# Moving head diagonals and convolution taps on ScalarE, and making the expert tile lists and the last scatters at other places

### What is the reference?

```
x = x + mlstm(group_norm(x))           # 8 heads of 32, inner width 256
t = x as tokens
t = t + causal_attend(layer_norm(t))   # softmax over the 4 batches, causal
t = t + moe(layer_norm(t))             # 8 experts, top 2, 128 -> 512 -> 128

mlstm:  x_m, z = up(xs);  x_act = silu(conv4(x_m));  q, k from x_act, v from x_m
        D = exp(lc_i - lc_j + ig_j - m), lower triangle;  C = (q k^T) * D
        h = (C / norm) v, normalized per head;  out = ((h + skip*x_act) * silu(z)) @ W_down
attend: Q = tanh(H @ fc_w + fc_b);  e = Q . score_w;  C[t] = sum_{s<=t} softmax(e)[s] H[s]
moe:    y_e = gelu(xe @ W1[e] + b1[e]) @ W2[e] + b2[e];  out = sum of the top 2, weighted
```

### What does the change do?

The same instructions are issued, but for one weave product, its copy and two warm products, and in another order.

- ScalarE: `q_diagonal(t, 1)` leaves the end of step t-1 (for t = 0 the place ahead of step 0) and stands in step t behind `attn_turned(t-2)`, ahead of `exps(t, 3)`. `first_tap(t+3)` leaves the end of step t and stands behind `exps(t+1, 1)` of the next.
- The first list is made from blocks 0 to 5 (SEEN = 5). `tiles_left` is cut into four functions of 4 (5 for the second list), 5, 6 (4) and 6 instructions; `count(0)` and `ends(0)` stand ahead of `places_out(5)`, `rows(0)` and `start(0)` behind `places_out(6)`. SyncE's first loads no longer wait for block 6's scatters, which are waited for before round 2.
- TensorE has `rows_turn(7)` and `logits(7)` ahead of `list_firsts`, then two warm products and `counts(7)`. `list_firsts` also weaves the first list's experts, into `packs0`, which round 0 uses.
- The second list is made inside round 0: the four parts on VectorE at u = 1 to 4, `list_rest` on TensorE after `hidden(0, 6)`, with a wait for the fifth sum, and on VectorE at u = 7; `result(0, 6)` waits for it.
- GpSimd: `scatter(7, (0,))` stands ahead of the send of tile 0, `scatter(7, (1,))` ahead of that of tile 2.

```
-SEEN = T - 2
+SEEN = T - 3
 EARLY = 2
+LISTED = UNROLL - 2
...
             sp.wait_ge(sem("tails_written"), 16 * (E + 1))
+            for k in range(2):
+                for b in range(B):
+                    sp.wait_ge(sem(f"scattered{k}{b}"), 16 * (SEEN + 1))
...
-            q_diagonal(0, 1)
             for f in range(HALVES):
                 xm_copy(2, f)
...
                 if now:
                     exps(t, 1)
+                if 0 < t and t + 2 < T:
+                    for f in range(HALVES):
+                        first_tap(t + 2, f)
...
                 if two:
                     attn_turned(t - 2)
+                if now:
+                    q_diagonal(t, 1)
...
                 if nxt:
                     gtok_copy(t + 1)
-                    q_diagonal(t + 1, 1)
...
-                if t + 3 < T:
-                    for f in range(HALVES):
-                        first_tap(t + 3, f)
...
                 pe.wait_ge(sem("half_copied"), 4 * T)
-                tr(pO[0][0:1, 0:P], start[:, 0:1], ident[:, :]).then_inc(sem("firsts_turned"), 1)
+                pe.wait_ge(sem("late_tables_made"), 1)
+                mm(pO[0][0:1, P:P + PACKS], expert[:, 0:1], weave[:, :], start=True, stop=True
+                   ).then_inc(sem("experts_woven"), 1)
+                tr(pO[0][0:1, 2 * P:3 * P], start[:, 0:1], ident[:, :]).then_inc(sem("firsts_turned"), 1)
...
                 pe.wait_ge(sem("start_made"), 2)
-                pe.wait_ge(sem("late_tables_made"), 1)
-                mm(pO[1][0:1, 0:PACKS], expert[:, 1:2], weave[:, :], start=True, stop=True
+                pe.wait_ge(sem("firsts_listed"), 1)
+                pe.wait_ge(sem("y_summed"), LISTED - 1)
+                mm(pO[0][0:1, P:P + PACKS], expert[:, 1:2], weave[:, :], start=True, stop=True
...
             counts(6)
-            list_firsts()
             rows_turn(7)
             logits(7)
+            list_firsts()
+            warm(pA[0], 2)
             counts(7)
-            warm(pA[0], 4)
-            list_rest()
...
                     hidden(r, u)
+                    if opening and u == LISTED:
+                        list_rest()
+                    if opening and u == LISTED + 1:
+                        pe.wait_ge(sem("rest_listed"), 1)
...
             places(5)
+            taken(dve, SEEN, "count")
+            dve.wait_ge(sem("late_tables_made"), 1)
+            tiles_count(0)
+            tiles_ends(0)
             places_out(5)
...
             places_out(6)
-            taken(dve, SEEN, "count")
-            dve.wait_ge(sem("late_tables_made"), 1)
-            tiles_left(0)
+            tiles_rows(0)
+            tiles_start(0)
             list_firsts()
...
             places_out(7)
-            dve.wait_ge(sem("start_made"), 1)
-            tiles_left(1)
-            list_rest()
...
                 for u in range(UNROLL):
+                    if opening and u == 1:
+                        dve.wait_ge(sem("start_made"), 1)
+                        tiles_count(1)
+                    if opening and u == 2:
+                        tiles_ends(1)
+                    if opening and u == 3:
+                        tiles_rows(1)
+                    if opening and u == 4:
+                        tiles_start(1)
+                    if opening and u == LISTED + 1:
+                        list_rest()
...
             scatter(6, (0, 1))
-            scatter(7, (0, 1))
...
             for u in range(UNROLL):
+                if u % 2 == 0 and u < 4:
+                    scatter(7, (u // 2,))
                 send(0, u)
```

More of the change, by code:

```diff
@@ L273, in block_kernel @@
         packs = sb("packs", [1, PACKS], I32)
+        packs0 = sb("packs0", [1, PACKS], I32)
         tailrow = sb("tailrow", [1, E], I32)
@@ L1196, in round_ @@
             def round_(r, more):
-                behind = pe.value_load(doneby[0:1, bass.ds(r, 1)], min_val=0, max_val=E ** UNROLL - 1)
+                known = packs0[:, ROUNDS:2 * ROUNDS] if isinstance(r, int) and r == 0 else doneby
+                behind = pe.value_load(known[0:1, bass.ds(r, 1)], min_val=0, max_val=E ** UNROLL - 1)
+                opening = isinstance(r, int) and r == 0
                 for u in range(UNROLL):
@@ L1210, in _ @@
             pe.wait_ge(sem("w2_loaded"), 16 * E)
+            taken(pe, T - 1, "logit")
+            taken(pe, T - 1, "count")
             turn_in(0, 0)
@@ L1213, in _ @@
             round_(0, True)
+            pe.wait_ge(sem("experts_packed"), 2)
             with pe.Fori(1, ROUNDS - 1) as r:
@@ L1656, in step, with tiles_count @@
                     norm_b(t, 0)
-            def tiles_left(part):
+            def tiles_count(part):
                 half = 0.5 - 0.5 / ROWS
-                mine = place[:, part:part + 1]
                 chain(v.tensor_tensor(tls[:, :], offs[:, :], region0[:, :], ALU.subtract))
@@ L1668, in tiles_left, with tiles_ends @@
                     chain(v.tensor_tensor(tls[:, :], tls[:, :], tdone[:, :], ALU.subtract))
+            def tiles_ends(part):
+                mine = place[:, part:part + 1]
                 chain(v.tensor_tensor_scan(tend[:, :], eones[:, :], tls[:, :], 0.0, ALU.mult, ALU.add))
@@ L1673, in tiles_left, with tiles_rows @@
                 chain(v.tensor_tensor(ina[:, :], ina[:, :], past[:, :], ALU.subtract))
+            def tiles_rows(part):
+                mine = place[:, part:part + 1]
                 if part:
@@ L1682, in tiles_left, with tiles_start @@
                 chain(v.tensor_tensor(rowt[:, :], rowt[:, :], ina[:, :], ALU.mult))
+            def tiles_start(part):
                 chain(v.tensor_reduce(passed[:, :], past[:, :], AX.X, ALU.add))
@@ L1694, in list_firsts @@
             def list_firsts():
+                dve.wait_ge(sem("experts_woven"), 1)
                 dve.wait_ge(sem("firsts_turned"), 1)
-                v.tensor_copy(firstrow[:, 0:UNROLL * EARLY], pO[0][0:1, 0:UNROLL * EARLY]
+                v.tensor_copy(packs0[:, :], pO[0][0:1, P:P + PACKS]).then_inc(sem("experts_packed"), 1)
+                v.tensor_copy(firstrow[:, 0:UNROLL * EARLY], pO[0][0:1, 2 * P:2 * P + UNROLL * EARLY]
                               ).then_inc(sem("firsts_listed"), 1)
             def list_rest():
-                dve.wait_ge(sem("experts_woven"), 1)
-                v.tensor_copy(packs[:, :], pO[1][0:1, 0:PACKS]).then_inc(sem("experts_packed"), 1)
+                dve.wait_ge(sem("experts_woven"), 2)
                 dve.wait_ge(sem("rest_turned"), 1)
-                v.tensor_copy(firstrow[:, UNROLL * EARLY:], pO[0][0:1, P + UNROLL * EARLY:P + MOE_TILES]
+                v.tensor_copy(packs[:, :], pO[0][0:1, P:P + PACKS]).then_inc(sem("experts_packed"), 1)
+                v.tensor_copy(firstrow[:, UNROLL * EARLY:], pO[0][0:1, 2 * P + UNROLL * EARLY:2 * P + MOE_TILES]
                               ).then_inc(sem("rest_listed"), 1)
@@ L1788, in round_ @@
             def round_(r, more):
-                behind = dve.value_load(doneby[0:1, bass.ds(r, 1)], min_val=0, max_val=E ** UNROLL - 1)
-                packed = dve.value_load(ahead[0:1, bass.ds(r, 1)], min_val=0, max_val=E ** UNROLL - 1)
-                for u in range(UNROLL):
+                opening = isinstance(r, int) and r == 0
+                known = packs0[:, ROUNDS:2 * ROUNDS] if opening else doneby
+                coming = packs0[:, 0:ROUNDS] if opening else ahead
+                behind = dve.value_load(known[0:1, bass.ds(r, 1)], min_val=0, max_val=E ** UNROLL - 1)
+                packed = dve.value_load(coming[0:1, bass.ds(r, 1)], min_val=0, max_val=E ** UNROLL - 1)
+                for u in range(UNROLL):
+                    if opening and u == 1:
[9 more added lines that the diff above has]
+                        list_rest()
                     e = (packed >> (EBITS * u)) & (E - 1)
@@ L1806, in _ @@
             for u in range(2):
-                inputs(0, u, dve.value_load(ends[0:1, u:u + 1], min_val=0, max_val=E - 1))
+                inputs(0, u, dve.value_load(packs0[0:1, 2 * ROUNDS + u:2 * ROUNDS + u + 1], min_val=0, max_val=E - 1))
             round_(0, True)
```

2 lines of the change are left out of this document (1 added, 1 removed).

### Where does the old version spend its time?

One profiled execution on the slowest core, in us unless ns is written; L12 is line 12 of the kernel. 1 busy time (PEld: TensorE's weight loads), 2 busy tenths in 40 slices (PEclk: granted clock), 3 DMA queues, 4 the chain that ended last, 5 costly groups with the idle time before them and its releaser, 6 DMA issues.

```text
span 669.8 us, 12706 instructions
## 1 busy us (share of the span) xinstructions
PE 543.4 (81%) x3372; PEld 418.4 (62%) x3373; DVE 457.8 (68%) x1466; ACT 366.5 (55%) x924; POOL 282.5 (42%) x289
## 2 busy tenths in 40 slices
PE   5568998989989988988888988765288999999940
PEld 4444756757657566656656656544158899999940
DVE  7526586785858839949958837687665677776736
ACT  5166776684674865765674743634225555555520
POOL 7701024250252242642752823755754445454530
PEclk9568999998989979979988978865569999999985
DMA  6000000000000000000000400400132222222219
GB/s 161 30 2 0 1 1 0 1 1 0 1 1 1 0 1 9 24 1 4 30 1 9 132 19 17 141 20 25 44 85 74 70 60 61 68 62 61 66 46 344
DMA packets 34574, 28.08 MB, mean 42 GB/s; under 512 B 6823, under 2 KB 30265, under 8 KB 34528
## 3 DMA queue, kind: packets, MB, share of 16 engines
q1 hardware_dynamic: 24288, 16.45, 8.7%
q0 software_dynamic: 4352, 8.47, 3.5%
q10 hardware_dynamic: 5888, 2.62, 1.4%
HBM read 16.36 MB, written 11.67 MB: 42 GB/s over the span
## 4 chain that ended last, share of the span: by engine, by line
PE 44%; DVE 22%; ACT 11%; issue 9%; DMA 7%; SPq 4%; DVEq 1%; POOL 1%; POOLq 0%; ACTq 0%
PE pS L931 5%; PE pO L1191 5%; PE pO L950 5%; ACT w L561 4%; PE pS L1178 3%; DVE x_tok L1470 3%; PE pA L1178 2%; DVE cacc L1306 2%; PE pO L940 2%; PE pG L892 2%; DVE PT L1365 2%; PE pG L975 2%; DMA expert_out<-yT,vext 2%; PE pG L862 2%; DMA ktok<-expert_out 2%
## 5 line engine op out<-in xcount | busy, mean ns | idle before, releaser
L950 PEld LDWEIGHTS pO<-vext,PT 128*128 128x128 f32 x512 | 65.0, 195 | 27.4 <-DVE PT L1365 20.0
L950 PE MATMUL pO<-vext,PT 128*128 128x33 f32 x512 | 65.5, 273 | 10.1 <-DVE PT L1365 10.1
L931 PE MATMUL pS<-w,xact 128*128 128x512 f32 x128 | 72.3, 649 | 0.0
L1933 POOL TENSOR_TENSOR var<-var,mhalf 128x16 f32<-128x16 f32 x16 | 49.1, 3073 | 52.0 <-DVE var L1397 51.9
L785 ACT ACTIVATE sz<-pA,b1f 128x128 f32<-128x128 f32 x144 | 41.3, 368 | 42.8 <-PE pA L1178 42.8
L586 ACT ACTIVATE D<-pA 128x512 f32<-128x512 f32 x64 | 37.9, 593 | 45.5 <-PE pA L926 45.1
L1941 POOL DMA_INDIRECT expert_rows<-xrow,slot x48 | 49.6, 1033 | 26.9 <-issue 11.5
L785 ACT ACTIVATE sx<-pS,b1f 128x128 f32<-128x128 f32 x144 | 41.2, 368 | 32.9 <-PE pS L1178 32.9
L1933 POOL TENSOR_TENSOR rs<-rs,mhalf 128x4 f32<-128x4 f32 x16 | 16.4, 1025 | 100.8 <-DVE rs L1483 53.5
L2000 POOL DMA_INDIRECT expert_out<-yT,vext x36 | 35.4, 984 | 49.2 <-DVE yT L1784 48.9
L1365 DVE TENSOR_TENSOR PT<-pS,D 128x512 f32<-128x512 f32 x64 | 44.0, 688 | 14.8 <-ACT D L586 9.1
(11 more groups left out here) (345 smaller groups left out, 1414.3 us busy)
## 6 DMA issues: line engine op xcount, KB each, us to landing
vs<-expert_rows SPq DMA_DIRECT2D x36, 65.0 KB, 1.8
vext<-expert_rows SPq DMA_DIRECT2D x36, 65.0 KB
x_tok<-in_x SPq DMA_DIRECT2D x8, 256.0 KB, 5.5
w<-in_L_ffn_W SPq DMA_DIRECT2D x8, 256.0 KB, 5.0
w<-in_L_ffn_W SPq DMA_DIRECT2D x1, 2048.0 KB, 9.3
xT<-expert_out SPq DMA_DIRECT2D x4, 512.0 KB, 4.8
out<-x_tok ACTq DMA_DIRECT2D x8, 256.0 KB, 7.1
expert_rows<-xrow,slot POOLq DMA_INDIRECT x48, 2.4
```

What stands on the lines that cost most here:

```text
L931: mm(pS[n % 2][:, :], xact2[t % 2][:, f, b, :], qbd2[t % 2][:, f, b].rearrange("p h i -> p (h i)"), start=True, stop=True).then_inc(sem("s ...
L950: last = mm(pO[b // 2][:, o:o + DE], PT[:, n % 2, h, :], vext2[t % 2][:, b, HPH * f + h, :], start=False, stop=True, skip_group_check=True)
L1933: g.tensor_tensor(ap, ap, mhalf[:, 0:n], ALU.pow).then_inc(sem(done), 1)
```

### How fast was the old version?

| | |
|---|---|
| three runs | 669.92 us median, 666.02 to 673.18 |
| the profiled execution | 671.59 us, span 669.8 us |
| busy share of the span | TensorE 81%, VectorE 68%, ScalarE 55%, GpSimd 42% |
| granted TensorE clock, mean | 0.883 of full speed |
| HBM traffic | 28.08 MB, 42 GB/s over the span |

### What did the forecast say?

No mixer engine is full; the chain stands on ScalarE's diagonals at step ends, TensorE's queue order in the drain, SyncE's queue at the handoff. Waits 13.3, clock 8.0, drain and handoff 8.0: 671.6 - 29.3 = 642.3 us, range 633 to 656.

### Faster or slower?

Change in run time: -5.0%.

The changed kernel took 637.7 us in the median of four runs (632.5 to 638.9), the kernel before 671.1 beside it (666.0 to 673.2): a ratio of 0.950, 95% interval [0.942, 0.958]. The profiled execution took 638.6 us (span 636.8). The forecast was 642.3, with 633 to 656 as its range.

A forecast was written before the change was run, and what follows sets the result against it.

The forecast's parts named there:

- the fc wait: Ends of steps 2 to 6: TensorE's wait before fc goes, 10.0 us in four steps and 1.3 in step 5.
- The clock: From fc to the state product: full rate returns once the wait goes; 8.0 us taken, range 0 to 10.7.
- rival A: Mixer: TensorE's clock falls anyway at other short waits, so only waits go: 650.3 us, chance 0.20.
- The ends of steps 0 and 1: No fc there; VectorE's waits for ScalarE's D shrink, gaining 2.2 and 1.3 us.
- Step 0: Block 0's diagonals land there without cover: cost between 0.7 and 2.6 us, 1.5 taken.
- Taps: 1.52 us moved behind the next step's second exponential, where ScalarE is idle: hidden, no separate gain.
- Drain: VectorE goes on at about 478.5 instead of waiting for block 7's logits until 483.62: 5.1 us gained.
- Handoff and drain: SyncE's queue moves 9.7 us earlier, less 0.5 for the list and 1.2 for scatters: 8.0 us gained.
- B: Mixer: VectorE and GpSimd are the next late, half of its 21.3 us goes back: 653.0 us, chance 0.13.
- C: Handoff gives nothing: the late third send delays its load and TensorE in rounds 1 and 2; 651.6 us, chance 0.06.
- D: Moved diagonals don't fit the early step; TensorE waits in mid-step and its clock falls: 692.8 us, chance 0.04.
- E: The fc product waits for something else, step ends keep their length, only 8.0 us come: 663.6 us, chance 0.07.

The follow-up runs named there:

- filled_wait: The kernel before, with two more TensorE products put into the wait ahead of fc in steps 2 to 7: 658.7 us, ratio 0.978.
- the single edits: The changed kernel with one handoff edit each: last four scatters one by one (636.4 us), all eight ahead of the first send (639.3), two warm products in round 0 (637.4).
- handoff_only: The changed kernel with ScalarE's moves (diagonals and taps) taken back: 666.7 us, ratio 0.991 to the kernel before.
- changed_again: The changed kernel run once more, unedited, beside three edited ones: 636.4 us, ratio 0.946 to the kernel before.
- three_mended: The changed kernel with block 0's diagonals ahead of step 0, two warm products in round 0, and block 7's last scatters one by one: 633.0 us, ratio 0.943.
- scatters_spread: The changed kernel with block 7's last four scatters one by one ahead of the second to fifth sends: 636.4 us, ratio 0.946 to the kernel before.

### Why was the prediction right, and where its terms were off?

**What bounds the kernel, and the fc wait: right.** Waits of 2.67 to 2.76 us ahead of fc are gone, to 0.2 or less, in four ends, and the stage is shorter by it.

**The mixer's size: 21.3 forecast, 25.6 measured.** The waits ahead of fc, 11.3 taken, gave 11.7. Three terms were too low, and one was missing.
- *The clock*, 8.0 taken and 10.7 as its end. From the start of fc to the end of the state product, as the prediction measured it, steps 2 to 6 took 5.2, 7.7, 7.4, 4.3 and 7.7 us before and 3.5, 4.3, 4.3, 4.4 and 4.3 now: 11.3 in all, and *filled_wait* gives 10.3 in the whole mixer. The discount of a quarter for a fall that doesn't need the wait (rival A) was wrong. (Nor were all four "at half rate" from fc's start on: in steps 2 and 3 fc took 1.71 and 1.57 us, and the rate fell within it.)
- *The ends of steps 0 and 1*, 2.2 and 1.3 taken as waits alone: 5.7 measured, from the second state product of step 0 to that of step 2. I had left out that the clock can fall behind them too, where there is no fc. At the start of step 2, the kernel before waited 1.35 us for VectorE's product of the earlier trace rows (149.24) and then ran at half rate. First before, then with the diagonals moved (a score product, and the stretch in the columns of the earlier trace rows):

```profile
152.68 1.91 PE L931 MATMUL pS<-w,xact 128*128 128x512 f32 x2
...
149.00:156.00 7.00, 5.66 (x26) 3.77 (x26) 3.21 (x9) 3.42 (x8) 1.72 (x1) 0.76 0.00 0
```

```profile
148.78 1.02 PE L931 MATMUL pS<-w,xact 128*128 128x512 f32 x2
...
147.00:154.00 7.00, 6.59 (x47) 5.47 (x48) 4.18 (x11) 4.34 (x10) 1.85 (x1) 1.00 0.00 0
```

  From the values product ahead of it to the next block's k product that is 6.0 against 4.3 us, 1.7 that no term held. In *filled_wait*, which fills nothing there, it isn't won.
- *Step 0*, 1.5 taken and 0.7 as its lower end: 0.7 measured.
- *The start of step 3*, where the prediction charged nothing, lost 2.6 us: 24.9 between its two state products, and 22.3 before. GpSimd's multiplication (the scaled v), VectorE's scan of the attention scores, TensorE's values product and a score product, first before, then changed:

```profile
189.52 1.96 POOL L1913 TENSOR_TENSOR vs<-vext,gtok 128x1056 f32<-128x1056 f32 x1
...
194.72 0.17 DVE L1446 TENSOR_TENSOR_SCAN emax<-esc 128x4 f32<-128x4 f32 x1
...
198.16 1.08 PE L950 MATMUL pO<-vext,PT 128*128 128x33 f32 x8 [0.34 <-DVE PT L1365]
```

```profile
183.67 1.97 POOL L1955 TENSOR_TENSOR vs<-vext,gtok 128x1056 f32<-128x1056 f32 x1
...
184.60 1.06 DVE L1463 TENSOR_TENSOR_SCAN emax<-esc 128x4 f32<-128x4 f32 x1
...
188.94 1.08 PE L955 MATMUL pO<-vext,PT 128*128 128x33 f32 x8 [1.24 <-DVE PT L1382]
...
191.61 1.92 PE L936 MATMUL pS<-w,xact 128*128 128x512 f32 x2
```

  With the fc wait gone the scores come before GpSimd has ended its multiplication. The scan, 0.17 us alone, then ends with it (185.66 and 185.64), VectorE is 0.9 us late with PT, and TensorE waits 1.24 us in place of 0.34. This is in all eleven profiles with the diagonals moved (1.05 or 1.06 us) and in none of the other three. In four of the eleven, this one among them, TensorE's rate fell behind the wait, which is the other 1.7.

Against the terms these are +0.4, +3.3, +2.2, +0.8 and -2.6, together 4.1 of the 4.3 missing; runs of one code differ by 1.9 us in this stretch. So that the mixer came out only 4.3 over the forecast is in part luck: an unseen gain and an unseen loss stood against each other.

**Taps: right**, hidden and without a gain.

**One end of the range was mis-added.** 14.1 (the diagonals with 0.7 for step 0), 10.7 and 10.5 are 35.3 and not 36, so that end is 636.3 and not 635.5; the range stays.

**Drain: 5.1 forecast, 4.7 measured.** From the last fc, block 7's logits came to VectorE after 20.65 us and before after 25.35; `start` was 1.6 us earlier, not 2.1.

**Handoff and drain: 8.0 forecast, 6.5 measured** (6.2 between the means of four old and three unedited new traces). SyncE's first load was 9.5 us earlier (9.7 forecast), the experts' first inputs 9.3 (10.8 forecast). What failed is the deduction between SyncE's gain and the end: 1.7 us taken, about 3 measured (9.5 - 6.5). Of the list I had 0.5 as the excess over a slack; its waits on TensorE are 0.37 and 0.44. The third send, 1.2 taken, was 4.5 us late and its load waited for by 1.53. And a term is missing: I charged the cut from four warm products to two in the drain only for `counts(7)` and not for TensorE's idleness ahead of round 0, 3.37 us instead of 1.66; the half rate behind it reached one tile further. As the single edits showed, these don't add: two or three limits stand level, and mending one frees less than its own size.

**The rivals.** A fell with *filled_wait*. B, that VectorE and GpSimd are the next late, came true at one place, the start of step 3, at 0.9 us and the rate behind it, and not at the price of 10.6. C had the right place and a too large price; TensorE did wait for the third load, once. D fell: the diagonals cost 0.7 us in step 0 and nothing in the later steps, where the loss of step 3 comes from another place. E fell with the fc rows. Contention with the scatters, which I didn't charge, wasn't seen: list instructions with two SBUF inputs took 0.16 or 0.17 us beside them, as at 473.58, inside a scatter of 473.44 to 474.39:

```profile
473.44 0.95 POOL L1983 DMA_INDIRECT expert_rows<-KVm  x1 [0.30 <-issue]
473.58 0.16 DVE L1717 TENSOR_TENSOR start<-start,beyond 128x1 f32<-128x1 f32 x1
```

By the rule of the Trainium skill (SBUF — State Buffer, Who interferes with whom), by which the second of the two is blocked for the whole of the first, this one would have ended at 474.39 or later; for a scatter the trace doesn't agree. I had stretched the rule: it speaks of GpSimd instructions that read SBUF, and the same section of the Trainium skill infers that issuing descriptors needs the write side, which a tensor_tensor doesn't take. For GpSimd's multiplication the trace agrees with the rule: the scan of step 3, which reads its tile as both inputs, ended 0.02 us after it. What I missed is that a wait taken away moves VectorE's work in time, and so beside other work on GpSimd, where no scatter is near.

### What carries over to other kernels?

When a trace shows a short wait of TensorE and half rate behind it, price both, at every place where such a wait stands, and not only at the one you came for; whether the rate is worth more than the wait can be tried in one edit, by giving TensorE idle work in the wait. A piece of 2.5 us that moves from where others wait for it to where its engine is free can be worth more than its length: here 25.6 us over seven ends of steps, 3.7 each. When a step starts earlier, look at what its small VectorE instructions now run beside on GpSimd: here one of 0.17 us became 1.06. In a handoff that passes through a queue, list what stands level with the wait that you take away (the queue's other entries, the first sends, the clock of the first tiles): each is a limit of its own, and a gain in one of them ends at the next.

### What did the runs show of the hardware?

Whether the rate falls behind a given wait can differ between runs of the same code. Step 5 of the kernel before ran fc at full rate behind 1.40 us; the same step in *handoff_only* ran it at half behind 1.49:

```profile
340.59 2.08 PE L980 MATMUL pG<-hnmT,fcwT 128*128 128x512 f32 x2 [1.49 <-ACT sz L517]
```

In the second half of step 7 *changed_again* and *three_mended*, whose mixers are alike but for step 0, waited for VectorE's same product for 2.05 and 2.04 us. The next score product took 1.91 us in the first and 1.02 in the second. The wait, and a stretch behind it in the columns of the earlier trace rows (clock 0.56 and 1.00):

```profile
384.25 1.08 PE L955 MATMUL pO<-vext,PT 128*128 128x33 f32 x8 [2.05 <-DVE PT L1382]
...
385.00:391.00 6.00, 6.00 (x25) 4.59 (x25) 2.35 (x7) 2.13 (x5) 4.93 (x5) 0.56 0.15 47
```

```profile
384.33 1.08 PE L956 MATMUL pO<-vext,PT 128*128 128x33 f32 x8 [2.04 <-DVE PT L1384]
...
385.00:391.00 6.00, 5.94 (x37) 4.35 (x38) 3.28 (x9) 2.63 (x6) 4.87 (x6) 1.00 0.15 47
```

The longer waits ahead of fc were another matter. In the two profiles that have them with nothing put in (steps 2, 3, 4 and 6 of *before* and *handoff_only*), the rate fell behind all eight, and the stretch to the end of the state product took 1.7 us more in step 2 and 2.9 to 3.3 more in the others. But it fell at different points, so one product's time can hide it. In step 6 of *handoff_only* fc itself ran at nearly full rate behind 2.75 us, and what followed did not:

```profile
390.03 1.13 PE L980 MATMUL pG<-hnmT,fcwT 128*128 128x512 f32 x2 [2.75 <-ACT sz L517]
...
390.00:397.30 7.30, 7.27 (x25) 5.12 (x26) 0.19 (x1) 3.03 (x4) 0.00 (x0) 0.58 0.01 3
```

So of my "four like step 4 and one exception" the four held in both profiles, and the exception did not. In the eleven profiles with the diagonals moved, fc took 1.12 to 1.13 us in steps 2, 3, 4 and 6 of every one. In step 5 it took over 1.5 in seven of them (1.91 in *scatters_spread*), without a wait just ahead of it. The fall began earlier there: TensorE had waited for VectorE's PT, and z's products behind that wait were already at half rate. In the changed kernel's profile:

```profile
314.97 1.08 PE L955 MATMUL pO<-vext,PT 128*128 128x33 f32 x8 [1.66 <-DVE PT L1382]
...
316.30 3.52 PE L867 MATMUL pG<-xT,wupT 128*128 128x512 f32 x4
```

That wait is 1.65 to 1.83 us in all eleven. In ten of them z's products slowed down behind it, and fc's time depends on how far the slow spell reached; in *changed_again*, behind 1.65 us, they took 1.98 us and nothing slowed down. What decides between the two the runs don't show.
